# Expert layer in 39 blocks with full blocks first, its routing and weight transposes placed between attention and blocks

## The edit

There is one region of rows for both halves, and one table with 39 blocks. The first nine are blocks that the first half's rows fill, one expert after another; the table of the other thirty counts over both halves, in 16 classes (8 experts, what both halves began and what only the second half adds). Positions of the second half go on from the counts of the first. A block's output is stored over its input rows, so the gather uses the rows of the scatter, and the computation of `back_of` is gone. The transposes of the expert weights move from the setup into the slots after the last tile of the first attention; the last quarter's routing moves from between the blocks to the same place; the first table moves from slot 15 to slot 16; first-half scatters end at slot 17, not 18. The blocks' buffers lie in the room of the raw `w1`.

```diff
@@ setup
-                        if b >= LEAD:
-                            expert_weights(b - LEAD)
...
-                                act.copy(w1h[:, 2 * pair + g, :], pbank(5 + g)).then_inc(wT_high, 1)
...
-                        if b == 2 * NQ:
+                        if b == 2 * NQ - 1:
                             dve.wait_ge(stats, B)
                             join_tiles(dve, stats_step, 0, 0, B)
...
-                                dve.tensor_tensor(w1l[:, 2 * pair + g, :], pbank(5 + g),
-                                                  w1h[:, 2 * pair + g, :].bitcast(F32), ALU.subtract
-                                                  ).then_inc(wT_low, 1)
...
-        NB = 2 * HB + E - 1
-        REGION = E * HB + E - 1
+        FIRST = 2 * HB - (E - 1)
+        HALF = 2 * HB + E - 1
+        ALL = 2 * B + E - 1
+        CLASSES = 2 * E
+        REGION = E * B + E - 1
...
+        xrow = nc.dram_tensor("expert_rows", [REGION * P, D], F32, kind="Internal").ap()
@@ routing, GpSimd
+                SCATTERS = {11: ((0, 0), (0, 1)), 12: ((1, 0), (1, 1)), 13: ((2, 0), (2, 1)), 14: ((3, 0), (3, 1)),
+                            15: ((4, 0), (4, 1), (5, 0)), 16: ((5, 1), (6, 0), (6, 1)), 17: ((7, 0), (7, 1))}
@@ routing, TensorE
                     if t == B:
                         pe.wait_ge(att0["shifted"], 3 * B)
-                        Tensor.pack(pe, 0)
                         Tensor.transpose_rows(pe, QH)
                     if t == B + 1:
+                        Tensor.pack(pe, 0)
                         Tensor.logits(pe, QH)
...
+                def last_quarter(pe, turn):
+                    turn(pe, (4, 5))
+                    Tensor.transpose_rows(pe, NQ - 1)
+                    turn(pe, (6, 7))
+                    Tensor.logits(pe, NQ - 1)
+                    turn(pe, (8, 9))
+                    Tensor.positions(pe, NQ - 1)
+                    turn(pe, (10, 11))
                 def between(pe, s):
-                    last = NQ - 1
-                    if s == 0:
-                        Tensor.transpose_rows(pe, last)
-                    if s == 2:
-                        Tensor.logits(pe, last)
+                    if s == -1:
+                        Tensor.count(pe, 1)
                     if s == 4:
-                        Tensor.positions(pe, last)
-                    if s == 6:
-                        Tensor.count(pe, 1)
-                    if s == 9:
                         Tensor.pack(pe, 1)
@@ routing, VectorE
-                def table(dve, h):
...
+                def first_table(dve):
+                    dve.wait_ge(counts_done, 1)
...
+                    dve.tensor_tensor(full, count, block_last[:].unsqueeze(1).to_broadcast([P, E, HB]), ALU.is_gt
                                       ).then_inc(table_step, 1)
...
+                def classes(dve):
...
+                def second_table(dve, piece):
+                    if piece == 0:
+                        dve.wait_ge(counts_done, 2)
...
-                    if t == COUNT_SLOT:
-                        Vector.table(dve, 0)
                     if t == B:
-                        Vector.words(dve, 0)
+                        Vector.first_table(dve)
                         Vector.columns(dve, QH)
...
+                def last_quarter(dve, low):
+                    low(dve, (4, 5))
+                    Vector.columns(dve, NQ - 1)
+                    low(dve, (6, 7))
+                    Vector.top_two(dve, NQ - 1)
+                    low(dve, (8, 9))
+                    Vector.rows(dve, NQ - 1)
+                    low(dve, (10, 11))
                 def between(dve, s):
...
+                    if s == -1:
+                        Vector.classes(dve)
+                    if 0 <= s < 4:
+                        Vector.second_table(dve, s)
                     if s == 5:
...
+                        Vector.words(dve, 1)
@@ experts
+            def turned(pe):
+                pe.wait_ge(wT_low, E)
+                pe.wait_ge(wT_out, E // 2)
...
+            def turn_weights(pe, groups):
...
+                    for i in range(4):
+                        part = (w1_sb[:, 2 * pair + g, i, :] if g < 2 else
+                                w2_sb[:, 2 * pair + i // 2, P * (i % 2):P * (i % 2) + P])
+                        mm = pe.transpose(pbank(W_BANKS[n])[:, P * i:P * i + P], part, ident[:])
+                    mm.then_inc(wT_done, 1)
...
                 def load(b):
-                    h, j = b // NB, b % NB
-                    if j == 0:
+                    h = int(b >= FIRST)
+                    if b in (0, FIRST):
                         route["table_rows_ready"](sp, h)
...
+                    if b in (0, FIRST):
                         route["rows_scattered"](sp, h)
...
+                def store(b):
+                    sp.wait_ge(o_ready, b + 1)
+                    sp.dma_start(xrow[bass.ds(rows.pop(b) * P, P), :], ob[:, b % OBUF, :]).then_inc(stored[b % OBUF], 16)
 
                 for b in range(XBUF):
                     load(b)
                 for b in range(ALL):
...
+                    store(b)
+                    if b == 0:
+                        load(XBUF)
+                    elif b == 3:
+                        for k in range(XBUF + 1, XBUF + 4):
+                            load(k)
+                    elif b > 3 and b + XBUF < ALL:
                         load(b + XBUF)
...
                 def transpose_in(b):
                     pe.wait_ge(x_in[b % XBUF], 16 * (b // XBUF + 1))
+                    if b == 0:
+                        turned(pe)
@@ combining
-                    if s in (NB + 10, NB + 14, NB + 18, NB + 22):
-                        Vector.combine(dve, (s - NB - 10) // 4)
+                    if s in (HALF + 7, HALF + 10, HALF + 13, HALF + 16):
+                        Vector.combine(dve, (s - HALF - 7) // 3)
@@ blocks of the program: TensorE (ScalarE and VectorE call weights_high, weights_low at the same slots)
+                def after0(pe, t):
+                    route["Tensor"].after_slot(pe, t)
+                    if t == B:
+                        moe["weights_begin"](pe)
+                        moe["turn_weights"](pe, (0, 1))
+                    if t == B + 1:
+                        moe["turn_weights"](pe, (2, 3))
+                    if t == B + 2:
+                        moe["banks_free"](pe)
+                        route["Tensor"].last_quarter(pe, moe["turn_weights"])
```

More of the change, by code:

```diff
@@ L88, in flamingo_kernel @@
         w2T = sb("w2T", [P, E, 2, D])
+        w1_sb = sb("w1_sb", [P, E, 4, P])
+        w2_sb = sb("w2_sb", [P, E, I])
+        w_loaded = sem("w_loaded")
         x_loaded = [sem(f"x_loaded{q}") for q in range(NQ)]
@@ L837, in flamingo_kernel @@
         iota_b = sb("iota_b", [P, 1])
-        block_starts = sb("block_starts", [P, HB])
+        block_starts = sb("block_starts", [P, B])
+        block_last = sb("block_last", [P, HB])
+        iota_c = sb("iota_c", [P, CLASSES])
         below = sb("below", [P, P])
-        tri = sb("tri", [P, E, E])
+        tri = sb("tri", [P, CLASSES, CLASSES])
         octal = sb("octal", [P, WORDS])
-        filled = sb("filled", [P, E, HB])
+        filled = sb("filled", [P, E, B])
+        begun = sb("begun", [P, E, HB])
+        full_of = sb("full_of", [P, E])
+        begun_of = sb("begun_of", [P, E])
         blocks_of = sb("blocks_of", [P, E])
-        blocks_tri = sb("blocks_tri", [P, E, E])
-        blocks_end = sb("blocks_end", [P, E])
-        passed = sb("passed", [P, E - 1])
+        blocks_tri = sb("blocks_tri", [P, CLASSES, CLASSES])
+        blocks_end = sb("blocks_end", [P, CLASSES])
+        full_end = sb("full_end", [P, E])
+        full_start = sb("full_start", [P, E])
+        not_done = sb("not_done", [P, E])
+        class_blocks = sb("class_blocks", [P, CLASSES])
+        class_row = sb("class_row", [P, CLASSES])
+        passed = sb("passed", [P, CLASSES - 1])
         passed_b = sb("passed_b", [P, E - 1])
+        row_parts = sb("row_parts", [P, 2 * CLASSES])
+        class_of = sb("class_of", [P, 1])
+        wrap = sb("wrap", [P, 1])
         expert_of = sb("expert_of", [P, 2])
@@ L914, in routing @@
             per_row = REGION * D
-            CLEARS = 2 * -(-per_row // ZC)
+            CLEARS = -(-per_row // ZC)
             def sync(sp):
                 sp.wait_ge(zero_ready, 1)
[L919 to L923, removed]
+                flat = xrow.rearrange("(p r) d -> p (r d)", p=P)
+                for c0 in range(0, per_row, ZC):
+                    n = min(ZC, per_row - c0)
+                    sp.dma_start(flat[:, c0:c0 + n], zeros[:, 0:n]).then_inc(cleared, 16)
             class Pool:
+                SCATTERS = {11: ((0, 0), (0, 1)), 12: ((1, 0), (1, 1)), 13: ((2, 0), (2, 1)), 14: ((3, 0), (3, 1)),
+                            15: ((4, 0), (4, 1), (5, 0)), 16: ((5, 1), (6, 0), (6, 1)), 17: ((7, 0), (7, 1))}
                 def constants(pool):
```

(188 more changed lines are left out.)

174 lines of the change are left out of this document (46 added, 128 removed).

## What the kernel has to compute

```python
probs = jax.nn.softmax(x @ router_w.T)            # 8 experts
topk_w, sel = jax.lax.top_k(probs, 2)             # 2 of them for each token
combine = (one_hot(sel, E) * topk_w[..., None]).sum(axis=1)
h = jnp.einsum('td,eid->tei', x, w1)              # 128 -> 512
y = h[..., INTER:] * silu(h[..., :INTER])
out = jnp.einsum('tei,ehi,te->th', y, w2, combine)
```

## The kernel as it stood

| | before |
|---|---|
| median of 3 runs, us | 383.6 (383.56 to 384.65) |
| profiled execution: time, span, us | 385.84, 384.1 |
| TensorE, VectorE, ScalarE, GpSimd busy, us | 303.9, 286.2, 205.7, 210.6 |
| mean granted TensorE clock | 0.866 |
| HBM read, written, MB | 10.38, 15.47 |

### Profiler output for the unedited kernel

How to read it: one execution, slowest core, us unless ns; L and a number is a source line. 1 busy time by engine, 2 the same in 40 slices (tenths; PEclk the granted TensorE clock), 3 DMA queues, 4 the chain that set the end, 5 groups by cost and what they waited for, 6 DMA issues and landing times.

```text
span 384.1 us, 7986 instructions
## 1 busy us (share of the span) xinstructions
PE 303.9 (79%) x2298; PEld 216.9 (56%) x2298; DVE 286.2 (74%) x847; ACT 205.7 (54%) x551; POOL 210.6 (55%) x385
## 2 busy tenths in 40 slices
PE   4997899788787957299989988759767859797764
PEld 3685455465454735187778766636445635464553
DVE  1496889988999894247655566659999998799674
ACT  3644588755656533034455544447556748676622
POOL 6215745533676744723700536344787747978681
PEclk9999599968989686579999999977888678968989
DMA  4870696000000000222322433210100000000002
GB/s 112 233 204 3 273 423 278 0 2 3 3 20 20 24 20 22 68 62 78 111 70 84 111 96 103 65 34 16 30 27 16 14 3 0 3 0 2 3 27 83
DMA packets 29351, 26.37 MB, mean 69 GB/s; under 512 B 5556, under 2 KB 27517, under 8 KB 28797
## 3 DMA queue, kind: packets, MB, share of 16 engines
q1 hardware_dynamic: 27261, 21.66, 17.4%
q0 software_dynamic: 2048, 4.20, 3.8%
HBM read 10.38 MB, written 15.47 MB: 67 GB/s over the span
## 4 chain that ended last, share of the span: by engine, by line
DVE 35%; PE 33%; issue 8%; ACT 7%; POOL 6%; DMA 1%; SPq 0%; DVEq 0%; POOLq 0%
DVE pr L481 7%; DVE mx L447 5%; DVE smm L500 5%; PE scores_ps L1385 5%; PE scores_ps L365 5%; PE bank L303 4%; PE bank L1367 3%; ACT pr L428 3%; DVE xs L1505 2%; PE bank L1369 2%; PE bank L1368 2%; PE bank L1376 2%; ACT pT L392 1%; POOL rstd L123 1%; PE bank L352 1%
## 5 line engine op out<-in xcount | busy, mean ns | idle before, releaser
L428 ACT ACTIVATE pr<-pr 128x512 f32<-128x512 f32 (+1 forms) x96 | 50.7, 551 | 25.8 <-DVE pr L481 25.7
L303 PE MATMUL bank<-ident,pr 128*128 128x128 f32 x320 | 63.1, 330 | 0.5
L392 ACT COPY pT<-bank 128x512 f32<-128x512 f32 (+1 forms) x96 | 47.9, 515 | 18.4 <-PE bank L303 17.0
L447 DVE TENSOR_REDUCE mx<-scores_ps 128x8 f32<-128x616 f32 x64 | 49.2, 791 | 6.5 <-PE scores_ps L365 6.5
L365 PE MATMUL scores_ps<-kbd,work 32*128 32x308 f32 x256 | 38.3, 566 | 19.3 <-DVE pr L481 18.5
L303 PEld LDWEIGHTS bank<-ident,pr 128*128 128x128 f32 x320 | 47.2, 171 | 6.8 <-ACT work L419 4.7
L481 DVE TENSOR_TENSOR pr<-scores_ps,mx 128x512 f32<-128x512 f32 (+1 forms) x96 | 49.6, 571 | 0.1
L1463 POOL DMA_INDIRECT back<-expert_outs,back_of x32 | 31.2, 974 | 33.2 <-DMA expert_outs<-ob 24.8
L1418 DVE TENSOR_TENSOR yb<-sgb,bank 128x256 f32<-128x256 f32 x46 | 19.3, 420 | 32.5 <-ACT sgb L1397 32.4
L953 POOL DMA_INDIRECT expert_rows<-xrn,row_of x32 | 31.6, 989 | 19.8 <-DVE row_of L1152 12.2
L500 DVE TENSOR_REDUCE smm<-pr 128x16 f32<-128x1024 f32 x32 | 38.9, 1216 | 3.4 <-ACT pr L428 2.9
(11 more groups left out here) (234 smaller groups left out, 683.3 us busy)
## 6 DMA issues: line engine op xcount, KB each, us to landing
expert_rows<-back SPq DMA_DIRECT2D x4, 2048.0 KB, 14.4
xblk<-expert_rows SPq DMA_DIRECT2D x46, 64.0 KB, 1.8
expert_outs<-ob SPq DMA_DIRECT2D x46, 64.0 KB
w_sb<-in_L_ffn_w_dram SPq DMA_DIRECT2D x4, 512.0 KB, 5.8
xs<-in_x_dram SPq DMA_DIRECT2D x4, 256.0 KB, 4.1
w_sb<-in_L_ffn_w_dram SPq DMA_DIRECT2D x4, 256.0 KB, 6.7
expert_rows<-back SPq DMA_DIRECT2D x2, 448.0 KB, 16.3
out_dram<-xs SPq DMA_DIRECT2D x3, 256.0 KB, 2.3
```

The source lines that it names most:

```text
L303: mm = pe.transpose(ps[:, c0 + P * i:c0 + P * i + P], pr[:, u, P * c:P * c + P], ident[:])
L392: act.copy(pT[:, 4 * P * n:4 * P * n + P * len(chunks)], ps[:, c0:c0 + P * len(chunks)]).then_inc(pT_ready, 1)
L428: act.activation(part, part, ACT.Exp, scale=SCALE).then_inc(exp_done, 1)
L447: dve.tensor_reduce(max_parts(v)[1 + half], sc[:, RG // 2 * half:RG // 2 * half + RG // 2], AX.X, ALU.max).then_inc(max_ready, 1)
```

## Timing with the edit

Faster: a run takes 3.3% less time than it did.

The changed kernel takes 371.76 us (median of 10 runs, 370.01 to 377.11), the kernel before 384.37 us beside it (383.56 to 385.8): a ratio of 0.9672, 95% interval 0.9645 to 0.9700, or 12.6 us less. Ratios are taken over fast runs alone: a run more than 1.5% above the fastest of its kernel is left out of them, but not of the medians. The profiled execution took 372.55 us, with a span of 370.8 us and a mean granted clock of 0.868.

A forecast was written before the change was run, and what follows sets the result against it. The prediction took VectorE, TensorE and GpSimd to bound the kernel in turn, stage by stage. From 383.6 us it took 5 (setup), 2.3 (first attention) and 16.3 (blocks) off and added 7 (drain): 367 us, range 359 to 375.

The forecast's parts named there:

- seven blocks fewer: In the blocks' stage: 39 blocks remain, at the undisturbed 1.69 us each, 65.9 us; seven fewer give 11.8 us less.
- Setup: Start of the kernel: 48 weight transposes and their evictions leave; they cost TensorE 7.2 us, partly overlapped, so 5 us less.
- First attention: Last full slot, paced by VectorE: ten small operations of the first table leave, at 0.23 us each, 2.3 us less.
- Drain: Stretch before block 0: takes the moved work plus the last quarter's serial routing, at clock 0.50; 7 us more.
- Blocks: Blocks' stage: 75.6 us in place of 91.9, with combining still costing 6.7 us; 16.3 us less.
- The first blocks, free of the last quarter's routing: Eight blocks from 162 to 183 us took 21 us, 7.5 us too much; that excess was to go.
- the second table: In the blocks' stage: the second table among the first slots was to cost some 3 us.
- Second attention and channel mixing: The last two stages, after the blocks: claimed to stay as they were.
- The way to slower: At block 9: late second-half scatters stop blocks about 12 us; with a drain 7 us dearer, 386 us; chance of slower 0.03.

## Review

### Why the prediction came out 5 us too low

The forecast was 367 us with a range of 359 to 375; measured were 371.76. The direction and the largest term, seven blocks fewer, were right, and the size was off by a quarter: 12.6 us less, not 16.6.

The main cause is the number of blocks. With seven further blocks put back at the end of the changed kernel's table, and nothing else touched, it took 385.79 us, 1.0009 of the kernel before (0.9976 to 1.0042). The forecast took 11.8 us for the seven blocks and 4.8 us for all the rest of the change together. That rest, some hundreds of lines, comes to nothing measurable, between 0.9 us less and 1.6 us more: what it wins in one place it pays in another.

Point by point, from the traces. The stages are those of one execution of each kernel, and the same code differs by 1 to 3 us between kernels:

- Setup, forecast 5 us less: 3.8 less (37.05 to 33.27 us until the first tile's transpose; 31.7 to 33.3 in the four kernels that have this setup).
- First attention, forecast 2.3 us less by taking the first block table out of the last full slot: 1.9 less, with 2.15 us less work for VectorE (93.31 to 91.16 us busy). The stage's code took 97.6 to 100.5 us in these four kernels, so the 1.9 alone would show little.
- Drain, forecast 7 us more: 8.3 more. The reasons given, a serial routing chain and weights and table load in front of block 0, were the right ones. With the weight transposes put back into the setup the drain fell by 4.2 us and the setup grew by 3.1, about as much. Those 4.2 us hold the Silu table's load too, which then was off the chain; taken off the chain alone, it gave 0.8 us. What remains is mainly the last quarter's routing, a serial chain at half the clock.
- Blocks, forecast 16.3 us less: 12.85 less (91.10 to 78.25 us). This is the term that was mis-sized. It had two parts. Seven blocks at 1.69 us were to give 11.8 us; they gave 13.1 (78.25 against 91.36 us with them put back), 1.87 us each. The first blocks, free of the last quarter's routing, were to give another 4.5 us: 7.5 us over the undisturbed pace, less 3 for the second table. With equal numbers of blocks the stage takes 91.10 us before and 91.36 after, so in sum nothing came.
- Where those 4.5 us went. The 7.5 us were read too large. The forecast counted blocks by their TensorE records and was left with eight from 162 to 183 us; but ten had begun by then, and their last matmuls follow two or three blocks behind the first. This filling of the pipeline comes in any order, and it was taken for the routing's excess. From first matmul to first matmul, the first ten distances add up to 22.2 us before, 5.3 over ten times 1.69, and to 19.6 after: 2.6 us less. One of the ten is a new wait of 3.43 us, for block 9's load behind block 3's store; with that load issued one store earlier it was 2.07 us.
- And 2.1 us of the gain are lost at the end. With only 16 blocks behind the first half's, not 23, the third of VectorE's four combinations of the first half now ends behind the last block's first matmul, and the fourth begins there, where before only the fourth did. From that matmul to the second attention it takes 8.4 us, before 6.3, and with the seven blocks put back 5.7. The last block's first matmul and the combinations (L1583, before L1505) of the changed kernel (start us, us, what):

```profile
234.03 1.16 DVE L1583 SCALAR_TENSOR_TENSOR xs<-back,weight,xs 128x128 f32<-128x128 f32 x4
235.04 0.49 PE L1445 MATMUL bank<-w1l,xbh 128*128 x1
240.40 1.13 DVE L1583 SCALAR_TENSOR_TENSOR xs<-back,weight,xs 128x128 f32<-128x128 f32 x4
```

And of the kernel before:

```profile
241.69 1.13 DVE L1505 SCALAR_TENSOR_TENSOR xs<-back,weight,xs 128x128 f32<-128x128 f32 x4
247.43 0.49 PE L1367 MATMUL bank<-w1l,xbh 128*128 x1
249.38 1.13 DVE L1505 SCALAR_TENSOR_TENSOR xs<-back,weight,xs 128x128 f32<-128x128 f32 x4
```

- Second attention and channel mixing, forecast unchanged: 3.05 us less in the profiled execution, in code that was not touched. It goes with the clock: the same code took 96.0 and 34.3 us with the seven blocks put back, at granted clocks of 0.79 and 0.90, and 94.7 and 32.6 us in the changed kernel, at 0.83 and 0.97. Both values occur among the kernels that have the change. In this pair of executions that is luck: without it the spans would differ by 10.3 us, not 13.3.
- The way to slower, that block 9 waits some 12 us for the second half's scatters, did not come about: the first eight scatters of that half go out while the last quarter is still being routed, and GpSimd waits 1.0 us for the rest. TensorE's wait for block 9 was 1.00 us, and a store in the queue made it.

What stays open: whether moving the weights into the drain pays. Without the move block 0 began at 164.32 us, with it at 163.80 to 165.20 in three kernels whose code up to there is the same but for a table's length, so the traces show neither a cost nor a gain. The kernel without the move took 374.48 us in four runs (ratio 0.9648 to 0.9795), which overlaps the changed kernel's, and its later stages ran at a lower clock; whether that clock follows from the move is not shown.

### What to carry to other kernels

Price a change that does several things by the part that removes work from the stage that sets the pace, and test that part by putting it back alone: here seven blocks were the whole gain that could be measured. Work that is moved into an idle stretch keeps its dependences and takes the clock of that stretch; count it at that price on the serial chain. Where an excess is read off a stage, take out what any order must pay, such as filling the pipeline, and list what else can fill the place of the wait that goes away: the order of loads and stores in one queue, and side work that slides into the end of a shorter stage.

### What the runs showed of the hardware

The busy drain did not raise the clock. It had been 1.00 up to 150 us; then TensorE stood idle for 2.36 us, until 152.06, and the clock was 0.50 when work went on. From 152 to 162.4 us TensorE was busy 10.23 of 10.40 us, with transposes and matmuls of 8 to 32 columns, and the clock stayed at 0.50:

```profile
152.00:162.40 10.40, 10.23 (x46) 9.43 (x46) 6.17 (x29) 2.95 (x6) 7.31 (x8) 0.50 0.25 77
```

It was 0.99 from 170.5 us on, when the blocks' matmuls had begun at 165.2. In the setup of the kernel before, where the transposes stood between the values' wide matmuls, the clock was 1.00 and each took 273 ns; in the drain they took 372 to 375 ns.

One and the same code for channel mixing took 32.6 us at a granted clock of 0.97 in two of the profiled kernels and 34.2 to 34.4 us at 0.90 in the four others. Three of the four have the change, so this difference of 1.7 us in an untouched stage does not come with it.

The Silu table load took 1.28 us, and ScalarE's next instruction started 0.01 us behind it (162.98 and 164.27 us). The Trainium skill, "ScalarE: Activation LUTs", section "What ACT_TABLE_LOAD costs", gives the same 1.28 us and 1.38 us more for a drain; this trace shows no such drain, and taking the load off the chain gave 0.8 us.
